# Layer-norm statistics moved from VectorE to ScalarE, and a bias from VectorE to TensorE

### What is the reference?

```python
h = tokens(x, W, b)                 # 16x16 patches in the order of a Hilbert curve: 256 rows of 192
h = concatenate([h, txt], axis=1)   # 32 images, L = 256 + 77 rows
q = layernorm(h)
key  = pw(depthwise_conv(q, 9 taps)) + pw_b
kern = einsum('blhi,hki->blhk', key * q, ak_w) + ak_b      # 12 heads, 9 scores each
v    = q @ pt_w.T + pt_b
h = h + sum over 9 taps of softmax(kern) * shifted v
xf = layernorm(h)
logits = xf @ Wg                    # 8 experts, the best two of each row, with a capacity
h = h + expert_ffn(xf)              # silu-gated, 192 -> 512 -> 192, weighted and added per row
```

### What was edited?

For all groups but the last, VectorE's slice statistics (`bn_stats`, `bn_aggr`) become a new function on ScalarE, `slice_moments`: a pass that sums a row to the scaled negative mean, and a pass that sums the squares of the differences. The copies of the first logits' transposes are no longer interleaved with the next pair's statistics; two of them are made, then the second slice's statistics, then the third copy, then the pair's statistics. The first slice's statistics open the iteration. The scores' bias is added in PSUM by one more matmul for each of a pair's three score tiles, and no longer by a VectorE pass over the group's scores.

```diff
+                def slice_moments(g, s):
+                    n = NSL * g + s
+                    act.wait_ge(window_done, n + 1)
+                    wait(act, ln2_step, NLN * (n + 1 - NSL))
+                    settled(act)
+                    for r in range(*SLICES[s]):
+                        ins = nc.scalar.activation(spare2[:, r, :], hg[g % 2][:, r, :], ACT.Identity,
+                                                   scale=-1 / (D * ROOT), accum_out=mv2[:, r, 0:1])
+                    ins.then_inc(mean2_done, 1)
+                    act.wait_ge(mean2_done, n + 1)
+                    for r in range(*SLICES[s]):
+                        ins = nc.scalar.activation(spare2[:, r, :], hg[g % 2][:, r, :], ACT.Square,
+                                                   bias=mv2[:, r, 0:1], scale=1 / ROOT, accum_out=mv2[:, r, 1:2])
+                    ins.then_inc(aggr2_done, 1)
...
                 for it in range(NG):
                     p = 2 * it
+                    if it > 1:
+                        slice_moments(it - 2, 0)
                     second = moments(p + 1)
...
                     values_out(p + 1, 0)
                     if it > 1:
-                        routing_out(it - 2, 0, AFTER, following)
+                        routing_out(it - 2, 0, AFTER - 1)
+                        slice_moments(it - 2, 1)
+                        routing_out(it - 2, AFTER - 1, AFTER)
+                        for _ in range(6):
+                            next(following, None)
                         values_out(p + 1, 1)
+                        all_of(following)
                         normalise_slice(it - 2, 1)
-                        routing_out(it - 2, AFTER, NQ, following)
+                        routing_out(it - 2, AFTER, NQ)
...
+                slice_moments(NG - 2, 0)
                 normalise_slice(NG - 2, 0)
                 high_parts(NG - 2, 0)
                 routing_out(NG - 2, 0, AFTER)
                 exponentials(NG - 1)
+                slice_moments(NG - 2, 1)
                 normalise_slice(NG - 2, 1)
...
                     dve.wait_ge(vk_loaded[g % 2], loads(g, 3))
-                    kbf = own[:, :, :].rearrange("p (r h) k -> p r (h k)", h=H)
-                    a = done(V.tensor_tensor(kbf, kbf, akb_sb[:, :].unsqueeze(1).to_broadcast([128, R, H * K]), ALU.add))
-                    after(a)
...
                 def slice_stats(g, s):
+                    if g < NG - 1:
+                        dve.sem_inc(window_done, 1)
+                        return
...
                     T, n = CT[c], HA * K
+                    T_.matmul(bankN[0:T, 0:2 * H * K], pick[:, 0:T], bias16[:, 2 * D:NBIAS], start=True, stop=False)
                     for t in range(3):
                         mm = T_.matmul(bankN[0:T, t * n:(t + 1) * n], ca[u][:, t, 128 * c:128 * c + T],
-                                       (akB_sb if t == 2 else akA_sb)[:, :], start=True, stop=True)
+                                       (akB_sb if t == 2 else akA_sb)[:, :], start=False, stop=(t == 2))
```

More of the change, by code:

```diff
@@ L59, with build @@
 WROW = 2 * F1 + NJ * D
-def build(nc, x, txt, wpatch, tokb, dw, pw, pwb, akA, akB, akb, ptA, ptB, ptb, wg, wgpair, W1, W2,
+def build(nc, x, txt, wpatch, tokb, dw, pw, pwb, akA, akB, ptA, ptB, ptb, wg, wgpair, W1, W2,
           ident, lower, revrank, valid, slotbase, tokid, tiling, out):
@@ L157, in build @@
             pt16 = sb("value_weights", [128, 2, 3 * D], fp16)
-            bias16 = sb("value_bias", [96, 2 * D], fp16)
+            NBIAS = 2 * D + 2 * H * K
+            bias16 = sb("bias_parts", [96, NBIAS], fp16)
             pick = sb("bias_rows", [96, 128], fp16)
@@ L180, in build @@
             xn = sb("group_normed", [128, R, D])
-            akb_sb = sb("akb_sb", [128, H * K])
             kmax = sb("kmax", [128, R * H])
@@ L189, in build @@
             pt32 = vx[1][:, 2 * K * 128:2 * K * 128 + 3 * D]
-            ptb32 = vx[1][:, 2 * K * 128 + 3 * D:2 * K * 128 + 5 * D]
+            ptb32 = vx[1][:, 2 * K * 128 + 3 * D:2 * K * 128 + 3 * D + NBIAS]
             raw0 = vx[(NG - 2) % 2][:, 0:WROW]
@@ L196, in build @@
             tmp2 = sb("tmp2", [128, 2, R])
+            spare2 = sb("spare_rows", [128, R, D])
             xTr = [sb(f"xTr{n}", [128, 3 * 128]) for n in range(2)]
@@ L265, in build @@
             aggr2_done = sem("aggr2_done")
+            mean2_done = sem("mean2_done")
             xn_ready, xh_ready, xl_ready = sem("xn_ready"), sem("xh_ready"), sem("xl_ready")
@@ L278, in build @@
                       (pt32[:, 0:D], ptA), (pt32[:, D:3 * D], ptB), (ptb32, ptb),
-                      (akb_sb[:, :], akb), (wgA[:, :], wg[0:128, :]), (wgP[:, :], wgpair), (wgC[:, :], wg[D2:D, :]), (low_sb[:, :], lower),
+                      (wgA[:, :], wg[0:128, :]), (wgP[:, :], wgpair), (wgC[:, :], wg[D2:D, :]), (low_sb[:, :], lower),
                       (rev[:, :], revrank), (val[:, :], valid), (sbase[:, :], slotbase), (tid[:, :], tokid), (tl[:, :], tiling)]
@@ L438, in slice_norm @@
                     layer_norm(mv2[:, ss, 0], mv2[:, ss, 1], tmp2[:, :, ss], rs2[:, :, ss], SLICES[s][1] - SLICES[s][0],
-                               ln2_step, NLN * n)
+                               ln2_step, NLN * n, back=3 if g < NG - 1 else 2)
                 def low_parts(g, s):
@@ L1195, in values @@
                     T, lo = CT[c], PAD + 128 * c
-                    T_.matmul(bankV[0:T, 0:2 * D], pick[:, 0:T], bias16[:, :], start=True, stop=False)
+                    T_.matmul(bankV[0:T, 0:2 * D], pick[:, 0:T], bias16[:, 0:2 * D], start=True, stop=False)
                     for half, parts in ((0, (0, 1)), (1, (0,))):
@@ L1609, in rep @@
         return np.broadcast_to(np.tile(np.asarray(v), n), (128, n * len(v)))
+    ptb, akb = np.asarray(a["L0_attn_pt_b"]), np.asarray(a["L0_attn_ak_b"])
+    biases = np.concatenate([ptb, ptb, akb[:HA * K], akb[:HA * K], akb[HA * K:], akb[HA * K:]])
     wgate = np.asarray(a["L0_ffn_Wg"])
@@ L1625, in _layout @@
         "x": xs, "txt": np.asarray(a["txt"]), "wpatch": wt, "tokb": rep(a["L0_tok_b"], 2), "dw": dwl, "pw": pwl,
-        "pwb": pwbl, "akA": akl[0], "akB": akl[1], "akb": rep(a["L0_attn_ak_b"]), "ptA": ptt[:128], "ptB": ptBl,
-        "ptb": rep(a["L0_attn_pt_b"], 2), "wg": wgate, "wgpair": wgpair, "W1": np.asarray(a["L0_ffn_W1"]),
+        "pwb": pwbl, "akA": akl[0], "akB": akl[1], "ptA": ptt[:128], "ptB": ptBl,
+        "ptb": rep(biases), "wg": wgate, "wgpair": wgpair, "W1": np.asarray(a["L0_ffn_W1"]),
         "W2": np.asarray(a["L0_ffn_W2"]), "ident": np.eye(128, dtype=f),
```

### What did one profiled run look like?

The page is one execution under the profiler, slowest core; times in us unless marked ns, Lnnn a source line. Parts: engine busy times, 40 slices in busy tenths (PEclk is TensorE's granted clock), DMA queues, the critical chain, the costliest instruction groups (busy, mean ns, idle before and its releaser), DMA issues. The chain is left out here.

```text
span 1376.8 us, 30627 instructions
## 1 busy us (share of the span) xinstructions
PE 1117.0 (81%) x9280; PEld 954.5 (69%) x9280; DVE 984.0 (71%) x2207; ACT 569.3 (41%) x1685; POOL 681.3 (49%) x533
## 2 busy tenths in 40 slices
PE   5899686979788787763443099999999999999995
PEld 5677564757676676552223078999999999999995
DVE  5116956899999999999897177666666666666663
ACT  2434353544545554512323054444444444444442
POOL 1000221366676665675767535555555554554544
PEclk9899798999999899885675599999999999999998
DMA  9069998554747564557721274444445554445442
GB/s 323 4 165 312 302 299 262 146 168 134 215 120 200 141 199 101 132 156 193 235 61 43 73 126 60 64 62 65 64 60 68 60 66 66 58 64 69 62 63 30
DMA packets 210997, 175.30 MB, mean 127 GB/s; under 512 B 118232, under 2 KB 194438, under 8 KB 210848
## 3 DMA queue, kind: packets, MB, share of 16 engines
q1 hardware_dynamic: 166592, 114.66, 34.4%
q0 software_dynamic: 34000, 33.80, 15.1%
q10 hardware_dynamic: 10256, 24.88, 4.9%
HBM read 69.39 MB, written 87.89 MB: 114 GB/s over the span
## 5 line engine op out<-in xcount | busy, mean ns | idle before, releaser
L1418 POOL DMA_INDIRECT out<-yb,meta x175 | 288.7, 1650 | 282.0 <-DMA out<-yb,meta 197.1
L139 POOL DMA_INDIRECT expert_inputs<-slot_rows,slots x176 | 226.9, 1289 | 68.8 <-issue 59.3
L1445 ACT ACTIVATE silu<-bankG 128x256 f32<-128x256 f32 (+1 forms) x368 | 136.7, 372 | 278.1 <-PE bankG L1527 277.7
L1487 DVE TENSOR_TENSOR hidden<-silu,bankU 128x256 f32<-128x256 f32 (+1 forms) x368 | 149.7, 407 | 120.5 <-PE bankU L1527 61.7
L1183 PE MATMUL bankK<-normedT,conv_w 128*128 128x333 f16 x1296 | 220.6, 327 | 15.6 <-DVE normedT L752 10.1
L1183 PEld LDWEIGHTS bankK<-normedT,conv_w 128*128 128x128 f16 x1296 | 135.1, 107 | 82.2 <-DVE normedT L752 11.8
L810 DVE TENSOR_TENSOR hidden_group<-hidden_group,prod 128x960 f32<-128x960 f32 (+1 forms) x135 | 173.4, 1284 | 0.5
L792 DVE TENSOR_TENSOR prod<-window_values,kb 128x960 f32<-128x960 f32 (+1 forms) x135 | 171.1, 1273 | 3.4
L1540 PE MATMUL bankY<-expert_weights,hidden_high 128*128 x700 | 172.3, 246 | 0.4 <-issue 0.4
L1541 PE MATMUL bankY<-expert_weights,hidden_high 128*128 x700 | 172.4, 246 | 0.0
L1542 PE MATMUL bankY<-expert_weights,hidden_low 128*128 x700 | 172.2, 246 | 0.0
(11 more groups left out here) (200 smaller groups left out, 2420.8 us busy)
## 6 DMA issues: line engine op xcount, KB each, us to landing
patches<-in_x SPq DMA_DIRECT2D x16, 1536.0 KB, 8.6
expert_inputs<-slot_rows ACTq DMA_DIRECT2D x6, 3430.0 KB, 20.7
token_rows<-rowbuf SPq DMA_DIRECT2D x32, 492.0 KB
window_values<-token_rows SPq DMA_DIRECT2D x32, 264.0 KB, 5.6
hidden_group<-token_rows SPq DMA_DIRECT2D x32, 264.0 KB, 6.3
window_values<-token_rows SPq DMA_DIRECT2D x32, 192.0 KB, 5.9
kb<-token_rows SPq DMA_DIRECT2D x32, 148.5 KB, 4.8
token_rows<-rowbuf SPq DMA_DIRECT2D x32, 148.0 KB
```

The costliest lines, as they stand in the source:

```text
L139: nc.gpsimd.indirect_dma_start(out=xslots[:, :], out_offset=bass.IndirectOffsetOnAxis(ap=idx[g % 2][:, k, r:r + 1], axis=0), in_=xrow[g % ...
L1418: nc.gpsimd.indirect_dma_start(out=out[:, :], out_offset=bass.IndirectOffsetOnAxis(ap=to, axis=0), in_=yb[v][:, c, :] if real else yb[v][0 ...
L1487: V.tensor_tensor(hf[j % 2][:, 0:s], sg[j % 2][:, 0:s], bankU[j][:, 0:s], ALU.mult)\
```

### How long did it take before?

| what | us |
|---|---|
| median of three runs (1376.60 to 1383.93) | 1376.64 |
| the profiled execution's own time | 1378.59 |
| its span in the trace | 1376.8 |
| VectorE busy, 350 to 420 us | 67.88 of 70 |
| TensorE busy there, granted clock 0.93 | 57.20 |
| ScalarE busy there | 31.43 |
| VectorE busy, 700 to 760 us | 50.23 of 60 |
| TensorE busy, 760 to 1377 us (experts) | 569.69 of 617 |

### Faster or slower?

New time over old: 1.0135, so slower.

The changed kernel takes 1397.69 us (1395.85 to 1399.14 in four runs) beside 1378.03 us for the kernel before in the same comparison. The ratio is 1.0135, with a 95% interval of 1.0118 to 1.0153. The prediction was 1358 us.

A forecast was written before the change was run, and what follows sets the result against it. VectorE's order was taken to release ScalarE and, through it, TensorE in the middle loop. TensorE's path gains some 2.5 us a group, 15 us in six groups, plus perhaps 5 us in the tail: 20 us, giving 1358 us, range 1343 to 1374.

The forecast's parts named there:

- 5.4 had been read from the rows: Middle loop: VectorE loses three groups of instructions, 5.4 us a group, about 40 us over the whole kernel; 40 us not expected.
- the sum: TensorE's path per group: gains 1.4 + 2.1 us, less about 1 us for six bias multiplications, some 2.5 us.
- The wait for the pair's low parts: TensorE, middle loop: low parts come about 1.4 us earlier, removing most of a 1.83 us wait.
- The transposes of the second slice: TensorE, middle loop: would go on at about 381.2 instead of 383.35, a gain of 2.1 us.
- The wait: TensorE, before the second slice's transposes: some 6.5 us replaces the 1.49 us wait; the 5.25 us wait disappears.
- The ten statistics passes: ScalarE, between the second logits' copy and the second slice's transposes: ten added passes taking 4.2 us.
- The six bias multiplications: TensorE's path in each group: six added multiplications cost about 1 us.
- The case that the prediction made against itself: Each group 1 to 2 us longer, tail's logits late: 1387 us; slower by over 0.5% had a chance of 0.09.
- the lower clock: Middle loop, in the opposing case: TensorE's longer wait brings it onto the path; 1 to 2 us a group for all causes.
- passes that don't overlap their accumulator reads: ScalarE, middle loop, in the opposing case: part of each group getting 1 to 2 us longer.
- late logits in the tail: Behind the loop, in the opposing case of 1387 us: the tail's logits come late as well; no separate size given.
- The tail: Behind the loop, VectorE alone: gains perhaps 5 us by shedding one group's statistics and a bias addition.

### Why was the prediction wrong?

**The main cause.** In the changed kernel ScalarE makes the first copies of the logits' transposes in one run and leaves the next pair's twelve statistics passes until after them. This turns TensorE's two waits, 5.25 us and 1.49 us, into a single one of 6.50 us, ahead of the second slice's transposes. TensorE comes out of it at 1.2 GHz and stays there for all that follows up to the next patches: 13.65 us for work that took 7.10 us at 2.4 GHz in the kernel before. With that wait filled by 42 useless multiplications, and nothing else altered, the stretch took 7.10 us again and the kernel 1370.26 us instead of 1397.69. The lower clock behind the wait is therefore the loss, and not ScalarE's longer queue, which stood unaltered in that run. The wait's length alone doesn't set the price. In the first of the six groups the kernel before waited 11.09 us at the old place, ahead of the logits, and what follows was slow for only 230.10 - 225.52 = 4.58 us; the changed kernel waited 11.53 us at the new place, and 13.64 us were slow.

```profile
225.52 0.59 PE L1245 MATMUL bankN<-wgA,xTr 128*128 128x8 f32 x2 [11.09 <-ACT xTr L617]
...
230.10 1.44 PE L1183 MATMUL bankK<-normedT,conv_w 128*128 128x333 f16 x9
```

**What was right.** VectorE did lose 5.7 us a group (5.4 had been read from the rows), and the sum didn't count it as time won. The wait for the pair's low parts was to get 1.4 us shorter and got (7.1 - 1.1) / 4 = 1.5 us shorter. The transposes of the second slice were forecast 2.1 us earlier from the convolution's start and came 2.55 us earlier (15.08 instead of 17.63 us). The wait was forecast at some 6.5 us and was 6.50 us. The ten statistics passes were put at 4.2 us and took 4.08 us. The six bias multiplications were put at about 1 us and took about 0.1 us each.

**The step that failed.** The sum added up what TensorE's path gains up to the start of the second slice's transposes, 1.4 + 2.1 us less about 1 us for the bias, and ended there. It took what follows at the speed that it had before. The missing term is 13.65 - 7.10 = 6.55 us. About 2.15 us come back, because the stretch behind the old 5.25 us wait is now at full speed: from the logits' multiplications to the last nine convolution steps it takes 378.87 - 376.57 = 2.30 us, where the kernel before took 380.43 - 375.98 = 4.45 us. Net, the clock costs 6.55 - 2.15 = 4.4 us a group. In the mean of the four middle groups, the way from the counts' multiplication to the first transposes became 1.43 us shorter and from there to the second slice's transposes 2.54 us shorter, as the sum had it or better; from there to the next counts it became 7.25 us longer, 6.55 us of it up to the next patches. So the group became 3.27 us longer (78.42 after 75.15 us) and not 2.5 us shorter. The trace of the kernel before had the sign of it: two of the logits' multiplications took 0.60 us behind the 5.25 us wait and 0.29 us elsewhere. The case that the prediction made against itself named the lower clock, but as one cause among three, with 1 to 2 us a group for all of them. Of the other two, passes that don't overlap their accumulator reads did not occur (the passes follow each other every 0.35 and 0.44 us), and late logits in the tail did.

**The clock falls in every group.** The wait of 6.5 us and the slow stretch stand in each of the four middle groups, and in the two at the ends with waits of 11.53 and 6.92 us. The mean granted clock of a group is 0.87, beside 0.93 before and 0.97 with the wait filled. The Trainium skill, in "TensorE: Matmul & The Clock Gate", section "HAM oscillation — how this bites in real kernels", describes a loop with a wait for a transfer in every iteration, where the clock falls each time and the price is paid in every iteration anew. This case's trace agrees, with a wait for ScalarE in the transfer's place: 13.65 us instead of 7.10 us in each of these four groups.

**The statistics themselves.** In the new order their move gained next to nothing. With the slice statistics back on VectorE and the order and the bias kept as changed, the kernel took 1395.63 us (1.0134 of before, where the whole change is 1.0135), again with a long wait (6.91 us) and 13.65 us at the lower clock. In that kernel the group was 78.78 us. The bias on TensorE alone took 1371.68 us, 5.5 us less than before: that part of the change gains. These two kernels differ only in the order of ScalarE's copies and the pair's passes, and that order costs 24 us. Whether the statistics on ScalarE would gain something with the old order was not tried.

**The tail.** The part behind the loop, where VectorE works alone, was forecast to gain some 5 us; it became 1.6 us longer (from the loop's last multiplication of the counts to the kernel's last one, 738.93 - 625.88 = 113.05 us before and 758.59 - 643.95 = 114.64 us after). The softmax does begin earlier, but the second slice's statistics stand behind ScalarE's exponentials, so that the logits' transposes wait and the window's sums wait behind them. The lower clock is in it too: four of the sum's multiplications right behind these logits take 3.76 us, where they took 1.96 us before. VectorE's timeline of the changed kernel has the wait for TensorE's sum, which was 0.31 us before:

```profile
696.20 1.36 DVE L815 TENSOR_TENSOR expert_weights<-window_values,kb 128x1152 f32<-128x1152 f32 x1 [4.75 <-PE bankH L1334]
```

With the statistics on VectorE the same tail took 756.11 - 644.35 = 111.76 us.

### What carries over to other kernels?

A wait of TensorE isn't priced by its length alone: look at the clock of the work behind it, and compare the durations of the same instruction on both sides of the wait. In this kernel two waits with work between them (5.25 and 1.49 us) cost less than one of nearly the same sum (6.50 us) ahead of 7.10 us of gapless work. When a reordering moves a wait, extend the sum to the end of the stretch behind it; a filling with useless multiplications is a short test that tells the clock from the queue.

### What did the runs show of the hardware that was not expected?

The low clock outlasted the wait by very different times. Behind 5.25 us of waiting the work was slow for about 4.45 us in the kernel before and up to 6.7 us with the bias on TensorE; behind 6.50 us it was slow for 13.65 us and a little of the patches, although TensorE didn't pause for more than a moment in it. The length of the wait doesn't decide it: 4.58 us were slow behind 11.09 us in the kernel before. Nor does much work ahead of the wait: in the first group of the filled kernel 6.14 us of multiplications, then 6.78 us of waiting, still left 13.64 us slow. What TensorE makes right behind the wait differs (the logits' multiplications and convolution steps at the old place, transposes at the new one), but whether that decides was not tested. Forty-two multiplications whose results nobody reads made the kernel 27 us faster than the same kernel without them, and 0.6% faster than the kernel before. The six bias multiplications cost little: the next multiplication starts 0.1 us behind each.
